# Attention results kept by part with tokens side by side, and a projection in 36 passes per token tile

### Which function is being tuned?

```python
def _L0_attn_ref(x, W_qkv, b_qkv, W_proj, b_proj):
    b, n, c = x.shape                                   # 32, 165, 192
    qkv = x @ W_qkv + b_qkv
    q, k, v = jnp.split(qkv, 3, axis=-1)
    q = q.reshape(b, HEADS, n, HIDDEN)                  # 8 heads, 192 channels each
    k = k.reshape(b, HEADS, n, HIDDEN)
    v = v.reshape(b, HEADS, n, HIDDEN)
    energy = jnp.einsum('bhqd,bhkd->bhqk', q, k)
    attn = jax.nn.softmax(energy, axis=-1) / jnp.float32(HIDDEN ** 0.5)
    out = jnp.einsum('bhal,bhlv->bhav', attn, v)
    out = out.reshape(b, n, HEADS * HIDDEN)
    return out @ W_proj + b_proj

h = jnp.concatenate([tok(x), txt], axis=1)
h = h + _L0_attn_ref(_layernorm(h), ...)
h = h + _L0_ffn_ref(_layernorm(h), ...)                 # eight experts, two per token
```

### What does the change do?

The high and low parts are kept part by part: `o_h[channel, part, token]` for the first 128 channels, and `o_th[64 * (part % 2) + channel, part // 2, token]` for the last 64, so that two parts share the 128 rows. A token tile is projected in 3 x 8 + 3 x 4 = 36 passes in place of 40, each with neighbouring columns as its stationary operand. The copies out of PSUM (`o_high`, `o_low`) sort the queries of a head into parts: a head's 165 queries are read every eighth column, in one or two runs of parts (`runs_of`), and the last 64 channels once more by the part's parity (`parities`). Each part is written as 21 tokens; the first product of a head that does not begin on a token boundary writes over the padding of the head before, so `o_high` waits for the `o_low` of the head before. `pv` makes 168 columns in place of 166, the last three from cleared probabilities. The projection's weights are loaded and split to match, and a small buffer that holds GpSimd's and VectorE's waits in the program is halved (`TICKS`).

```diff
@@ -29,7 +29,7 @@
 PATCH = 16
 HIDDEN = 512
 TOP_K = 2
-TICKS = 64
+TICKS = 32
 CHUNKS = 4
 TILES = 4
 COUNT_STEP = 8
@@ -110,6 +110,8 @@
     HALF = HEADS // 2
     assert HALF * S <= HEADS * T0
     SP = S + 1
+    QP = S + 3
+    GROUP = -(-S // HEADS)
     VS = sum(V_TOKENS[1])
     ROWS = S * HEADS
     W = HEADS * D
@@ -206,7 +208,8 @@
         wq_hb = sa("wq_hb", [128, 3 * W], F32R)
         wp_h = sa("wp_h", [128, HEADS, D], F32R)
         wp_l = sa("wp_l", [128, HEADS, D], F32R)
-        wp_hl = sa("wp_hl", [128, HEADS, D], F32R)
+        wp_th = sa("wp_th", [128, HALF, D], F32R)
+        wp_tl = sa("wp_tl", [128, HALF, D], F32R)
         proj_bias = sa("proj_bias", [T0, D])
         gate_t = sa("gate_t", [128, 2, E])
@@ -241,15 +244,16 @@
         k_h = sa("k_h", [128, ROWS + 1], F32R)
         k_l = sa("k_l", [128, ROWS + 1], F32R)
         k_hl = sa("k_hl", [128, ROWS + 1], F32R)
-        o_h = sa("o_h", [128, 2, ROWS], F32R)
-        o_l = sa("o_l", [128, ROWS], F32R)
-        o_l1 = sa("o_l1", [128, ROWS], F32R)
+        o_h = sa("o_h", [128, HEADS, SP], F32R)
+        o_l = sa("o_l", [128, HEADS, SP], F32R)
+        o_th = sa("o_th", [128, HALF, SP], F32R)
+        o_tl = sa("o_tl", [128, HALF, SP], F32R)
         v_h = sa("v_h", [LOAD, HEADS, 2, D], F32R)
         v_l = sa("v_l", [LOAD, HEADS, 2, D], F32R)
         v_out = sa("v_out", [LOAD, V_SLOTS, 2, 2 * D], F32R)
         probs = sa("probs", [T0, 3, 2, SP])
-        pt2_h = sa("pt2_h", [T0, 2, 2, SP], F32R)
-        pt2_l = sa("pt2_l", [T0, 2, 2, SP], F32R)
+        pt2_h = sa("pt2_h", [T0, 2, 2, QP], F32R)
+        pt2_l = sa("pt2_l", [T0, 2, 2, QP], F32R)
         xt_h = sa("xt_h", [128, 2, VS], F32R)
         xt_l = sa("xt_l", [128, VS], F32R)
         xt_l1 = sa("xt_l1", [128, VS], F32R)
@@ -382,6 +386,25 @@
                 begin = c.start(LAST) + uses.size("last", e)
             return begin + (seq.index(name) + 1)
 
+        def runs_of(g):
+
+
+
+            token, j = divmod(S * g, HEADS)
+            runs = [(0, HEADS - j, j, token)]
+            if j:
+                runs.append((HEADS - j, j, 0, token + 1))
+            return runs
+
+        def parities(first, n, j):
+
+            for odd in range(2):
+                skip = (odd - j) % 2
+                count = (n - skip + 1) // 2
+                if count:
+                    i_ = first + skip
+                    yield odd, slice(i_, i_ + 2 * count - 1, 2), slice((j + skip) // 2, (j + skip) // 2 + count)
+
         def part_of(turn):
             if not isinstance(turn, int):
                 return "mid"
@@ -492,7 +515,7 @@
             as_heads = w_raw[1][:].rearrange("p a (h n) -> p a h n", h=HEADS)
             sp.dma_start(as_heads[:, 0], wp[0:128]).then_inc(w_loaded[3], 16)
             for half in range(2):
-                sp.dma_start(as_heads[half * D1:(half + 1) * D1, 1], wp[128:D]).then_inc(w_loaded[3], 16)
+                sp.dma_start(as_heads[half * D1:(half + 1) * D1, 1, 0:HALF], wp[128:D, half::2]).then_inc(w_loaded[3], 16)
 
             sp.wait_ge(w_rows_cleared, 1)
             sp.wait_ge(bias_high, 1)
@@ -761,8 +784,8 @@
                     step(rs_polish(0))
                 return step.n
 
-            pads = [q_h[:, :, ROWS:], q_l[:, ROWS:], q_l1[:], o_l1[:], k_h[:, ROWS:], k_l[:, ROWS:], k_hl[:, ROWS:],
-                    xt_h[:], xt_l[:], xt_l1[0:64, :], h_in[:], h_res[:], base[:], z_row[:]]
+            pads = [q_h[:, :, ROWS:], q_l[:, ROWS:], q_l1[:], k_h[:, ROWS:], k_l[:, ROWS:], k_hl[:, ROWS:],
+                    xt_h[:], xt_l[:], xt_l1[0:64, :], h_in[:], h_res[:], base[:], z_row[:], pt2_h[:, :, :, SP:], pt2_l[:, :, :, SP:]]
             for p in pads:
                 step(nc.gpsimd.memset(p.bitcast(F32) if p.dtype == F32R else p, 0.0))
             step(nc.gpsimd.memset(xt_l1[64:128, :].bitcast(F32), 1.0))
@@ -867,7 +890,7 @@
             a.wait_ge(w_loaded[3], 16 * 3)
             as_heads = w_raw[1][:].rearrange("p a (h n) -> p a h n", h=HEADS)
             nc.scalar.copy(wp_h[:], as_heads[:, 0])
-            nc.scalar.copy(wp_hl[:], as_heads[:, 1]).then_inc(w_high, 1)
+            nc.scalar.copy(wp_th[:], as_heads[:, 1, 0:HALF]).then_inc(w_high, 1)
             a.wait_ge(emb_stored, 16 * (B + 1))
             a.wait_ge(bias_placed, 32)
             nc.scalar.copy(minus_half[0:1, 3:4], minus_half[0:1, 3:4]).then_inc(stage1_done, 1)
@@ -923,14 +946,20 @@
             def probs_t_h(i, g):
                 a.wait_ge(probs_t_full, i * HEADS + (g + 1))
                 src = probs_t_bank[0:T0, 0:2 * SP].rearrange("p (t s) -> p t s", t=2)
-                nc.scalar.copy(pt2_h[:, g % 2], src).then_inc(probs_t_high, 1)
+                nc.scalar.copy(pt2_h[:, g % 2, :, 0:SP], src).then_inc(probs_t_high, 1)
 
             def o_high(i, part, g):
                 src = use(part, i, ("pv", g))
-                cols = slice(S * g, S * (g + 1))
-                nc.scalar.copy(o_h[:, 0, cols], src[:, 0:S])
-                nc.scalar.copy(o_h[0:64, 1, cols], src[0:64, SP:SP + S])
-                nc.scalar.copy(o_h[64:128, 1, cols], src[0:64, SP:SP + S]).then_inc(ring_act, 1)
+                if g:
+                    a.wait_ge(ring_dve, position(part, i, ("pv", g - 1), "d"))
+                by_run = lambda s_: s_.rearrange("p (m i) -> p i m", i=HEADS)
+                main, pair = by_run(src[:, 0:QP]), by_run(src[0:64, QP:2 * QP])
+                for first, n, j, token in runs_of(g):
+                    i_, js, s_ = slice(first, first + n), slice(j, j + n), slice(token, token + GROUP)
+                    nc.scalar.copy(o_h[:, js, s_], main[:, i_, :])
+                    for odd, i2, j2 in parities(first, n, j):
+                        last = nc.scalar.copy(o_th[64 * odd:64 * odd + 64, j2, s_], pair[:, i2, :])
+                last.then_inc(ring_act, 1)
 
             def turn(i, part):
                 nxt = part != "last"
@@ -1117,7 +1146,7 @@
             v.wait_ge(w_high, 4)
             as_heads = w_raw[1][:].rearrange("p a (h n) -> p a h n", h=HEADS)
             nc.vector.tensor_tensor(wp_l[:], as_heads[:, 0], wp_h[:].bitcast(F32), ALU.subtract)
-            nc.vector.tensor_tensor(wp_hl[64:128], as_heads[64:128, 1], wp_hl[64:128].bitcast(F32), ALU.subtract).then_inc(w_low, 1)
+            nc.vector.tensor_tensor(wp_tl[:], as_heads[:, 1, 0:HALF], wp_th[:].bitcast(F32), ALU.subtract).then_inc(w_low, 1)
             v.wait_ge(w_low, 4)
             v.wait_ge(emb_stored, 16 * (B + 1))
             v.wait_ge(bias_placed, 32)
@@ -1248,14 +1277,19 @@
             def probs_t_l(i, g):
                 v.wait_ge(probs_t_high, i * HEADS + (g + 1))
                 src = probs_t_bank[0:T0, 0:2 * SP].rearrange("p (t s) -> p t s", t=2)
-                nc.vector.tensor_tensor(pt2_l[:, g % 2], src, pt2_h[:, g % 2].bitcast(F32), ALU.subtract).then_inc(probs_t_low, 1)
+                nc.vector.tensor_tensor(pt2_l[:, g % 2, :, 0:SP], src, pt2_h[:, g % 2, :, 0:SP].bitcast(F32), ALU.subtract).then_inc(probs_t_low, 1)
 
             def o_low(i, part, g):
                 src = use(part, i, ("pv", g))
-                cols = slice(S * g, S * (g + 1))
-                nc.vector.tensor_tensor(o_l[:, cols], src[:, 0:S], o_h[:, 0, cols].bitcast(F32), ALU.subtract)
-                nc.vector.tensor_tensor(o_l1[0:64, cols], src[0:64, SP:SP + S], o_h[0:64, 1, cols].bitcast(F32),
-                                        ALU.subtract).then_inc(ring_dve, 1)
+                by_run = lambda s_: s_.rearrange("p (m i) -> p i m", i=HEADS)
+                main, pair = by_run(src[:, 0:QP]), by_run(src[0:64, QP:2 * QP])
+                for first, n, j, token in runs_of(g):
+                    i_, js, s_ = slice(first, first + n), slice(j, j + n), slice(token, token + GROUP)
+                    nc.vector.tensor_tensor(o_l[:, js, s_], main[:, i_, :], o_h[:, js, s_].bitcast(F32), ALU.subtract)
+                    for odd, i2, j2 in parities(first, n, j):
+                        half = slice(64 * odd, 64 * odd + 64)
+                        last = nc.vector.tensor_tensor(o_tl[half, j2, s_], pair[:, i2, :], o_th[half, j2, s_].bitcast(F32), ALU.subtract)
+                last.then_inc(ring_dve, 1)
 
             def y_evac(i, part):
                 v.wait_ge(res_biased, i + 1)
@@ -1663,13 +1697,13 @@
                 dst = use(part, i, ("pv", g))
                 pe.wait_ge(probs_t_low, i * HEADS + (g + 1))
                 pe.wait_ge(v_loaded[g // HALF], i * 64 + 64)
-                for d0, d1, col in ((0, 128, 0), (128, D, SP)):
+                for d0, d1, col in ((0, 128, 0), (128, D, QP)):
                     pairs = []
                     for kt in range(2):
                         ph, pl = pt2_h[:, g % 2, kt, :], pt2_l[:, g % 2, kt, :]
                         vh, vl = v_h[0:T0, g, kt, d0:d1], v_l[0:T0, g, kt, d0:d1]
                         pairs += [(vh, ph), (vh, pl), (vl, ph)]
-                    last = passes(dst[0:d1 - d0, col:col + SP], pairs)
```

(13 more changed lines are left out.)

### What does the profiler show before the change?

One profiled execution on the slowest core, in us unless ns is written; L12 is line 12 of the kernel. 1 busy time (PEld: TensorE's weight loads), 2 busy tenths in 40 slices (PEclk: granted clock), 3 DMA queues, 4 the chain that ended last, 5 costly groups with the idle time before them and its releaser, 6 DMA issues.

```text
span 2694.9 us, 57915 instructions
## 1 busy us (share of the span) xinstructions
PE 2334.4 (87%) x18574; PEld 2241.6 (83%) x18574; DVE 1535.3 (57%) x4685; ACT 1252.4 (46%) x3796; POOL 1164.1 (43%) x2168
## 2 busy tenths in 40 slices
PE   2218999999999999999999999999999869998897
PEld 2218999889899998899899998899899768888887
DVE  2404556666655666565555566556555557676664
ACT  2204445455544554455544455555544434444443
POOL 0111344334444443344443443344434346776677
PEclk9655999999999999999998999999989979999999
DMA  6542343334334333343333433343334323333332
GB/s 169 133 124 69 97 101 88 90 91 101 84 99 105 86 88 91 89 102 83 89 99 80 105 88 88 92 98 86 86 89 105 77 56 62 67 63 60 66 63 31
DMA packets 269190, 238.45 MB, mean 88 GB/s; under 512 B 57599, under 2 KB 259923, under 8 KB 269084
## 3 DMA queue, kind: packets, MB, share of 16 engines
q1 hardware_dynamic: 223852, 206.60, 30.5%
q0 software_dynamic: 45296, 31.31, 7.2%
HBM read 121.53 MB, written 108.18 MB: 85 GB/s over the span
## 4 chain that ended last, share of the span: by engine, by line
PE 33%; issue 33%; POOL 21%; DVE 5%; SPq 2%; ACT 2%; DMA 2%; POOLq 1%; DVEq 0%; ACTq 0%
PE bank L1493 30%; POOL slot_rows L729 7%; PE bank L1658 2%; POOL probs L742 2%; POOL tick L625 2%; POOL rs L673 2%; DVE zs L1415 1%; ACT probs L919 1%; PE bank L1775 1%; DMA bias_raw<-in_L_attn_b_qkv 1%; SPq L440 1%; POOL h_res L735 1%; POOL rms L699 1%; POOLq L424 1%; DVE zs L1414 1%
## 5 line engine op out<-in xcount | busy, mean ns | idle before, releaser
L742 POOL TENSOR_TENSOR probs<-probs,row_inv 83x330 f32<-83x330 f32 x256 | 188.1, 735 | 565.4 <-DVE row_inv L1246 565.4
L1493 PE MATMUL bank<-pt_h,v_h 83*128 83x166 f32 (+1 forms) x1024 | 284.0, 279 | 0.5 <-DVE o_l L1257 0.5
L887 ACT CAST q_h<-bank 128x330 fp32r<-128x330 f32 x128 | 62.4, 487 | 456.8 <-PE bank L1493 456.8
L1493 PE MATMUL bank<-pt_l,v_h 83*128 83x166 f32 (+1 forms) x1024 | 272.7, 267 | 0.0
L1493 PE MATMUL bank<-pt_h,v_l 83*128 83x166 f32 (+1 forms) x1024 | 270.5, 267 | 0.0
L625 POOL TENSOR_TENSOR tick<-tick 1x1 f32<-1x1 f32 x331 | 70.4, 218 | 450.6 <-DVE mean_var L1166 150.0
L919 ACT ACTIVATE probs<-bank,neg_max 83x165 f32<-83x165 f32 x512 | 198.1, 392 | 126.2 <-DVE neg_max L1242 126.1
L729 POOL DMA_INDIRECT slot_rows<-z_row,slot_i x128 | 220.0, 1719 | 43.2 <-issue 37.5
L812 POOL DMA_INDIRECT out_rows<-y_out,token_i x128 | 206.0, 1609 | 47.1 <-issue 39.0
L1493 PE MATMUL bank<-k_h,q_h 128*83 128x166 f32 x512 | 137.5, 269 | 100.2 <-DVE k_hl L1148 58.8
L1267 DVE TENSOR_TENSOR h_mid<-bank,h_res 83x192 f32<-83x192 f32 x64 | 22.6, 354 | 347.6 <-PE bank L1493 347.6
(11 more groups left out here) (252 smaller groups left out, 8997.6 us busy)
## 6 DMA issues: line engine op xcount, KB each, us to landing
v_rows<-v_out SPq DMA_DIRECT2D x128, 288.0 KB, 2.6
v_h<-v_rows SPq DMA_DIRECT2D x128, 288.0 KB, 4.1
v_l<-v_rows SPq DMA_DIRECT2D x128, 288.0 KB, 5.9
v_rows<-v_out SPq DMA_DIRECT2D x128, 240.0 KB, 2.4
q_h<-q_h SPq DMA_DIRECT2D x32, 330.0 KB, 3.3
slot_rows<-empty_row POOLq DMA_DIRECT2D x8, 1313.0 KB, 24.2
zs_in<-slot_rows SPq DMA_DIRECT2D x32, 328.2 KB
up_raw<-in_L_ffn_w SPq DMA_DIRECT2D x8, 768.0 KB, 6.1
```

Of the source, the lines that this page charges most:

```text
L742: nc.gpsimd.tensor_tensor(p, p, row_inv[:, g, :].unsqueeze(2).to_broadcast([T0, 2, S]), ALU.mult).then_inc(probs_ready, 1)
L887: nc.scalar.copy(pairs[:, :, 2 * n:2 * n + 2], src[:, 0:2, 0:S].rearrange("p k s -> p s k"))
L1493: last = nc.tensor.matmul(dst, lhs, rhs, start=(n == 0), stop=(n == len(pairs) - 1))
```

### What were the times without the change?

| | before |
|---|---|
| time, median of 3 runs | 2706.04 us (2686.47 to 2711.29) |
| time of the profiled execution | 2696.68 us |
| span of the profiled execution | 2694.9 us |
| TensorE matmul busy | 2334.4 us (87%), 18574 instructions |
| TensorE weight load busy | 2241.6 us (83%) |
| VectorE busy | 1535.3 us (57%), 4685 instructions |
| ScalarE busy | 1252.4 us (46%), 3796 instructions |
| GpSimd busy | 1164.1 us (43%), 2168 instructions |
| mean granted TensorE clock, share of full | 0.915 |
| from 250 to 2150 us (attention): TensorE matmul, VectorE, ScalarE busy | 1782.5, 1120.3, 965.7 us of 1900 |

### Faster or slower?

New time over old: 1.0214, so slower.

The changed kernel took 2764.41 us (median of four runs, 2757.07 to 2768.91) beside 2708.66 us before: 1.0214 times the time before, interval 1.0145 to 1.0283. It is slower by about 2%, with an interval that lies wholly above 1, where about 140 us less were forecast.

A forecast was written before the change was run, and what follows sets the result against it. TensorE was taken to bound the 32 attention turns: 6.0 us saved in projection, minus 0.7 ahead of it and 1.0 in inner steps, gives 4.3 us a turn, about 140 us in all; 2565 us predicted, between 2525 and 2615.

The forecast's parts named there:

- The projection gets 6.0 us a turn shorter: Projection on TensorE: 72 dense passes take about 6.6 us, not 12.6; 1.3 us of the saving from eight fewer passes.
- The copies add about 1 us of steps and 0.4 to 0.9 us ahead of the projection: Result copies, 43 operations each on ScalarE and VectorE: inner steps grow about 1 us, VectorE's last subtraction delays projection 0.4-0.9 us.
- What follows the projection moves forward with it: End of each turn: q, k, the norm and the scatter start earlier with the shorter projection; no separate size given.
- The strongest way to the other side: Projection loads not long from stride: only 1.3 us a turn back, copies cost 2.4 or more; about 2740 us; slower 0.03.

### Why was the prediction wrong?

The main cause of the slower time is TensorE's clock. In 31 of the 32 turns the sorted copies made TensorE wait twice for VectorE, together 0.81 us in the mean, late in the inner steps (the stretch from a turn's first transposes of probabilities to its projection). After that the granted clock stood at half, 1.2 GHz, for 6.8 to 13.7 us, through products that started every 0.21 us in place of every 0.11. Time at 1.2 GHz in the inner steps rose from 2.07 to 12.69 us a turn; work there takes double, so by estimate half of the difference, 5.3 us a turn or about 165 us in 31 turns, was lost to the clock. With eight unread matmuls put into those two waits, and every copy left as it was, the clock stayed up and the kernel took 2662.54 in place of 2764.41 us. It gave back 102 us and not 165, since the added matmuls take 0.89 us a turn themselves and waits came out that the slow clock had covered, 0.86 us a turn ahead of the projection.

Point by point:

- **The projection gets 6.0 us a turn shorter: right.** It took 12.60 us before and 6.58 us after. The reason was right too: with the 36 passes reading every eighth column again, the loads went from 153 or 166 back to 253 ns and the projection to 11.27 us. So 4.69 us of the gain came from the stride, and 1.33 us from the eight passes less. The Trainium skill, page "SBUF — State Buffer", section "Door 1: The DMA port swizzle", says that SBUF has lines of 16 bytes and that each access that crosses to a new line pays a penalty. The stride here is 32 bytes, and the loads of 253 ns against 153 agree in direction.
- **The copies add about 1 us of steps and 0.4 to 0.9 us ahead of the projection: the waits were sized a little low, and their price was missed.** TensorE's waits in the inner steps rose by 0.78 us a turn. The forecast looked at ScalarE for them; the two that grew were for VectorE, whose subtraction of one head went from 0.46 to 1.10 us. The wait ahead of the projection was hidden by the slow clock, and showed at 0.87 us when the clock was kept up. With the clock up the inner steps were 2.4 to 2.5 us longer than before, the unread matmuls with them, where 1.7 were forecast. The step that failed is the one that took an added wait for its own length alone: the forecast's sum had no term for the clock, though the trace of before showed 4.5 us a turn at 1.2 GHz behind its longest stall, at the end of the turn. The Trainium skill, page "TensorE: Matmul & The Clock Gate", section "A second HAM failure mode: psum-queue depth-cycling", says of another kernel that TensorE's short idles between groups of matmuls were frequent enough to make the clock swing between half and full. These runs agree, with 12.69 us a turn at half the clock and 1.56 us once the waits were filled.
- **"What follows the projection moves forward with it" (q, k, the norm, the scatter): wrong.** The scatter of the turn before, a DMA that GpSimd issues from the buffer that the second norm writes, does not move: it is issued after the routing, in four issues, and must land. The shorter projection no longer covered it, the second norm waited for it (66.7 us in 29 turns), the subtractions behind the norm came later, and the end of the turn grew by 2.61 us. With the third and fourth q results put ahead of the norm on VectorE it returned from 13.79 to 11.08 us, and the kernel took 2679.93 us.
- **The strongest way to the other side: wrong in its reason.** The forecast named about 2740 us for the case that the long loads had another cause than the stride and the copies cost 2.4 us a turn. That is near the measured time by luck, since the loads did shorten and the time was lost to the clock and at the end of the turn.

In one turn the account closes: 4.3 us less were forecast and 2.56 us more measured, and of these 6.9 us the inner steps make 4.2 (5.91 in place of the 1.7 forecast) and the end of the turn 2.6. With both causes taken away, unread matmuls in the waits and the norm later, the kernel took 2611.91 us, 0.9611 of before. That is 152 of the 199 us between the forecast (2565) and the result; the rest was not traced to single terms, beyond the added matmuls themselves (0.89 us a turn at 0.111 us each) and 1.5 us a turn more at 1.2 GHz in the end of the turn than before.

The blame of the copies is shown by copying without sorting: the inner steps fell from 29.18 to 25.17 us and the kernel to 2642.62 us (run once). Removing only the order between the heads left it at 2769.75 us.

Which of the two waits matters was not tried by filling one alone, but the traces tie the long falls to the first. Without sorting only the second was left, 0.39 us, and behind it the clock fell for 3.4 or 6.8 us or not at all, where it had not fallen earlier in the turn. Without the order both were left, 0.29 and 0.38 us, and the clock fell for 13.7 us in 24 of 30 turns. In the first turn of the changed kernel the second stood alone, 0.67 us, and no fall came before the projection. What stays open: whether the copies on ScalarE or those on VectorE are to blame, since they were changed together, and why the clock stays at half so long although TensorE is then busy throughout.

### What carries over to other kernels?

On a stage that TensorE fills almost wholly, an added wait on its path is to be priced by what the clock does after it, and not by its length alone: look in the trace for where the clock already stands at half, and at what came before. When a stretch is shortened, list what used to finish under it (here a scatter that must land before a buffer is overwritten), since that does not move forward. A layout that makes every operand dense pays on TensorE, but its price stands where the data is sorted: many short copies on the engines that feed TensorE in lockstep.

### What did the runs show of the hardware?

- Waits of 0.27 and 0.52 us, with TensorE busy for 2.90 of 3.70 us, were followed by 13.22 us at 1.2 GHz. Matmuls without use in those waits kept 2.4 GHz in 28 of 30 turns and made the kernel 102 us faster. Longer waits early in the same steps (10.98 us busy of 12.56) were not followed by a fall in that turn. In one of 28 turns of the kernel before and in four without sorting they were, for 23.9 to 27.3 us; these runs do not say why.
- A load of 128x83 fp32r weights takes 153 to 174 ns in the mean from neighbouring columns and 253 to 255 ns from every eighth; with the stride, passes of 192 columns start every 0.157 us in place of every 0.09 us at the full clock.
- On VectorE a subtraction out of PSUM of 128 rows takes 0.18 us for 21 columns and 0.31 us for 147.
